# A DLRM tower: another order of Grams, gathers by units for half of the batch, and pair products packed in three blocks

### What is the reference?

```python
# 512 samples, 26 tables of 1000 to 125000 rows x 128, one dense vector of 128
e = stack([tbl_f[ids[:, f]] for f in range(26)], axis=1)          # 512 x 26 x 128
combined = concatenate([e, r_dense_x[:, None, :]], axis=1)        # 27 vectors a sample
z = einsum('bfd,bgd->bfg', combined, combined)[:, triu_i, triu_j] # 351 pairs
h = relu(concatenate([z, r_dense_x], axis=1) @ W_top1 + b_top1)   # 479 -> 512
h = relu(h @ W_top2 + b_top2)                                     # 512 -> 256
y = h @ W_top3                                                    # 256 -> 1
```

### Which lines change?

The third tile is gathered by units too. A Gram and some other work now take turns in `ORDER`, and the first Gram comes ahead of turn 7. The pairs of tiles 0 to 2 are split in two halves of output blocks. Columns of the Gram are dealt to the four quarters with a stride, and its four empty rows and one empty column hold second copies of five hot vectors (copied in `xt` by ScalarE, in place of memsets), so that the 351 pairs fit in three blocks of 128; the fold takes three masked copies in place of one.

```diff
-WHOLE_TILES = TILES - 1
+WHOLE_TILES = TILES // 2
-FOLDS = PER // 2
-FOLDED = PER - FOLDS
+PACKED = ((0, 5, 6), (1, 2), (3, 4))
+FOLDED = len(PACKED)
+TWICE = (FIRST_HOT + 1, FIRST_HOT + 2, FIRST_HOT + 3, FIRST_HOT + 5, FIRST_HOT + 6)
+TWICE_PIECES = ((0, 3), (3, 5))
+L1_DVE, L1_ACT = (0, 2), (1, 3)
-ORDER = (... ("turn", 7), ("gram", 0), ("dense", 0), ("gram", 1), ("gram", 2), ("turn", 8), ("turn", 9), ("gram", 3),
-         ("gram", 4), ("pairs", 0), ("turn", 10), ("gram", 5), ("layer 2", 0), ("turn", 11), ("gram", 6), ("layer 3", 0),
-         ("turn", 12), ("gram", 7), ("dense", 1), ("turn", 13), ("pairs", 1), ("turn", 14), ("layer 2", 1),
-         ("gram", 8), ("layer 3", 1), ("turn", 15), ("gram", 9), ("gram", 10), ("turn", 16), ("gram", 11), ("dense", 2),
-         ("turn", 17), ("gram", 12), ("pairs", 2), ("turn", 18), ("gram", 13), ("layer 2", 2), ("turn", 19), ("gram", 14),
-         ("layer 3", 2), ("gram", 15), ("dense", 3), ("pairs", 3), ("layer 2", 3), ("layer 3", 3))
+ORDER = (("gram", 0), ("turn", 7), ("gram", 1), ("turn", 8), ("gram", 2), ("turn", 9), ("gram", 3),
+         ("gram", 4), ("dense", 0), ("pairs a", 0), ("turn", 10), ("gram", 5), ("pairs b", 0), ("turn", 11), ("gram", 6),
+         ("layer 2", 0), ("turn", 12), ("gram", 7), ("layer 3", 0), ("gram", 8), ("dense", 1), ("pairs a", 1), ("turn", 13),
+         ("gram", 9), ("pairs b", 1), ("turn", 14), ("gram", 10), ("layer 2", 1), ("turn", 15), ("turn", 16), ("gram", 11),
+         ("layer 3", 1), ("turn", 17), ("gram", 12), ("dense", 2), ("pairs a", 2), ("pairs b", 2), ("turn", 18),
+         ("gram", 13), ("layer 2", 2), ("turn", 19), ("gram", 14), ("layer 3", 2), ("gram", 15), ("dense", 3),
+         ("pairs", 3), ("layer 2", 3), ("layer 3", 3))
 def move_gram(copy, n, quads):
-                width = VECTORS if q == QUADS - 1 else ROWS
-                    src = ps_g[ROWS * q:ROWS * q + width, ...][:, :, :, q * COLS + r * PER:q * COLS + (r + 1) * PER]
+                    src = ps_g[ROWS * q:ROWS * (q + 1), ...][:, :, :, q * COLS + r:(q + 1) * COLS:QUADS]
 # gpsimd
-            pool.memset(xt[:, 0:BATCH // 2, VECTORS:ROWS], 0.0).then_inc(pads_zeroed, 1)
-            t = WHOLE_TILES
+            for t in range(WHOLE_TILES, TILES):
 ...
 # tensor: gram
-                if t == WHOLE_TILES:
-                    pe.wait_ge(xt_dve, chunks_to(LAST_CHUNK + 1 + u, 0))
-                    pe.wait_ge(xt_act, chunks_to(LAST_CHUNK + 1 + u, 1))
-                elif u == 0:
-                    pe.wait_ge(xt_dve, chunks_to((t + 1) * CHUNKS - 1, 0))
-                    pe.wait_ge(xt_act, chunks_to((t + 1) * CHUNKS - 1, 1))
+                if t >= WHOLE_TILES or u == 0:
+                    needed = t * CHUNKS + (1 + u if t >= WHOLE_TILES else CHUNKS - 1)
+                    pe.wait_ge(xt_dve, dve_to(needed))
+                    pe.wait_ge(xt_act, act_to(needed))
 # tensor: layer_1_pairs(t, blocks)
-                pe.wait_ge(z_dve, (t + 1) * UNITS)
-                pe.wait_ge(z_act, (t + 1) * UNITS)
-                for n in l1_order(t):
-                    for c in range(FOLDS, FOLDED):
-                        pairs(n, c)
                 pe.wait_ge(folded, (t + 1) * UNITS)
-                for n in l1_order(t):
-                    for c in range(FOLDS):
+                for n in blocks:
+                    for c in range(FOLDED):
                         last = pairs(n, c)
                     last.then_inc(l1_done, 1)
 # vector: fold
-                mask = second_sb[:, :, None, None].broadcast_to([P, FOLDS, QUADS, GPU])
-                dve.copy_predicated(samples[:, 0:FOLDS], mask, samples[:, FOLDED:PER]).then_inc(folded, 1)
+                take(slice(0, 1), slice(0, 1), slice(5, 6)).then_inc(half_folded, 1)
+                take(slice(1, 4, 2), slice(2, 4), slice(2, 5, 2))
+                dve.wait_ge(half_folded, n + 1)
+                take(slice(0, 1), slice(1, 2), slice(6, 7)).then_inc(folded, 1)
 # vector: after gram UNITS + 1
-                    dve.memset(xt[:, BATCH // 2:BATCH, VECTORS:ROWS], 0.0).then_inc(pads_zeroed, 1)
 # scalar: ahead of ORDER with 0, after gram UNITS + 1 with 1
+            def copy_twice(half):
+                act.wait_ge(hot_xt_dve, (TWICE[-2] - FIRST_HOT + 1) // 2)
+                act.wait_ge(hot_xt_act, HOT // 2)
+                samples = slice(half * BATCH // 2, (half + 1) * BATCH // 2)
+                for first, end in TWICE_PIECES:
+                    last = act.copy(xt[:, samples, VECTORS + first:VECTORS + end],
+                                    xt[:, samples, TWICE[first]:TWICE[first] + end - first])
+                last.then_inc(second_copies, 1)
```

More of the change, by code:

```diff
@@ L76 @@
 CHUNKS = len(CHUNK_STARTS) - 1
-LAST_CHUNK = WHOLE_TILES * CHUNKS
-ALL_CHUNKS = LAST_CHUNK + 1 + UNITS
+assert CHUNKS == 1 + UNITS
+ACT_FROM = TILES * CHUNKS
 EARLY = HOT - 1
@@ L83 @@
 L2_ORDER = (0, 2, 1, 3)
-ORDER = (*(("turn", k) for k in range(EARLY, 7)),
-         ("turn", 7), ("gram", 0), ("dense", 0), ("gram", 1), ("gram", 2), ("turn", 8), ("turn", 9), ("gram", 3),
-         ("gram", 4), ("pairs", 0), ("turn", 10), ("gram", 5), ("layer 2", 0), ("turn", 11), ("gram", 6), ("layer 3", 0),
-         ("turn", 12), ("gram", 7), ("dense", 1), ("turn", 13), ("pairs", 1), ("turn", 14), ("layer 2", 1),
-         ("gram", 8), ("layer 3", 1), ("turn", 15), ("gram", 9), ("gram", 10), ("turn", 16), ("gram", 11), ("dense", 2),
-         ("turn", 17), ("gram", 12), ("pairs", 2), ("turn", 18), ("gram", 13), ("layer 2", 2), ("turn", 19), ("gram", 14),
-         ("layer 3", 2), ("gram", 15), ("dense", 3), ("pairs", 3), ("layer 2", 3), ("layer 3", 3))
+L1_DVE, L1_ACT = (0, 2), (1, 3)
[6 more added lines that the diff above has]
+         ("pairs", 3), ("layer 2", 3), ("layer 3", 3))
 def pair_row(i, j):
@@ L97, in pair_row, with vector_at, places_of_pairs, place @@
     return i * VECTORS - i * (i + 1) // 2 + j - i - 1
-def labels_of_slots():
-    labels, firsts, half = {}, 0, VECTORS // 2
-    for r in range(QUADS):
-        for c in range(FOLDS):
[L107 to L120, removed]
+def vector_at(position):
+    return position if position < VECTORS else TWICE[position - VECTORS]
+def places_of_pairs():
+    options = {}
+    for row in range(ROWS):
+        for column in range(COLS):
+            i, j = vector_at(row), vector_at(column)
+            if i != j:
+                c, r = divmod(column, QUADS)
+                chunk = [f for f in range(FOLDED) if c in PACKED[f]][0]
+                options.setdefault((min(i, j), max(i, j)), []).append((row, r, chunk, c))
+    taken = {}
+    def place(pair, seen):
+        for row, r, chunk, c in options[pair]:
+            spot = (row, r, chunk)
+            if spot not in seen:
+                seen.add(spot)
+                if spot not in taken or place(taken[spot][0], seen):
+                    taken[spot] = (pair, c)
+                    return True
+        return False
+    for pair in sorted(options):
+        assert place(pair, set())
+    return taken
 def slot_tables(row_counts):
@@ L155, in build @@
         z = sb("z", [P, 2, PER, P])
-        second_sb = sb("second_sb", [P, FOLDS], I32)
+        second_sb = sb("second_sb", [P, 4], I32)
         w1p_sb = sb("w1p_sb", [P, FOLDED, H1])
@@ L198, in build @@
         rows_landed = [[sem(f"rows_landed_{t}_{c}") for c in range(CHUNKS)] for t in range(WHOLE_TILES)]
-        wide_landed = sem("wide_landed")
-        unit_landed = [sem(f"unit_landed_{u}") for u in range(UNITS)]
+        wide_landed = [sem(f"wide_landed_{t}") for t in range(TILES)]
+        unit_landed = [[sem(f"unit_landed_{t}_{u}") for u in range(UNITS)] for t in range(TILES)]
         ident_zeroed = sem("ident_zeroed")
@@ L203, in build @@
         ident_ready = sem("ident_ready")
-        pads_zeroed = sem("pads_zeroed")
-        z_zeroed = sem("z_zeroed")
+        half_folded = sem("half_folded")
+        second_copies = sem("second_copies")
         transposed = sem("transposed")
@@ L223, in chunk_slots, with by_act, dve_to, act_to @@
             return range(CHUNK_STARTS[c], CHUNK_STARTS[c + 1])
-        def chunks_to(k, parity):
-            return len([x for x in range(k + 1) if x % 2 == parity])
+        def by_act(k):
+            return k % 2 == 1 or k >= ACT_FROM
+        def dve_to(k):
+            return len([x for x in range(k + 1) if not by_act(x)])
+        def act_to(k):
+            return len([x for x in range(k + 1) if by_act(x)])
         wide_ids = ids_sb[:, 0:WIDE * TILES].rearrange("p (t w) -> p t w", w=WIDE)
@@ L232, in move_chunk @@
         def move_chunk(copy, k):
-            if k > LAST_CHUNK:
-                first = WHOLE_TILES * P + (k - LAST_CHUNK - 1) * UNIT
+            t, c = divmod(k, CHUNKS)
+            if t >= WHOLE_TILES and c:
+                first = t * P + (c - 1) * UNIT
                 return copy(xt[:, first:first + UNIT, FIRST_STREAMED:FIRST_HOT],
```

(124 more changed lines are left out.)

12 lines of the change are left out of this document (2 added, 10 removed).

### Where does the old version spend its time?

One profiled execution on the slowest core, in us unless ns is written; L12 is line 12 of the kernel. 1 busy time (PEld: TensorE's weight loads), 2 busy tenths in 40 slices (PEclk: granted clock), 3 DMA queues, 4 the chain that ended last, 5 costly groups with the idle time before them and its releaser, 6 DMA issues.

```text
span 117.5 us, 2521 instructions
## 1 busy us (share of the span) xinstructions
PE 107.1 (91%) x738; PEld 93.5 (80%) x738; DVE 85.8 (73%) x201; ACT 82.0 (70%) x200; POOL 73.1 (62%) x78
## 2 busy tenths in 40 slices
PE   5999999999999986599599999699999999996892
PEld 5867787787786864599589998599898999985890
DVE  6599979998998974078997589922498984859211
ACT  5299999999999980178973497803599862889031
POOL 6778777777777777777777767777767730000000
PEclk9999999999999999999999999999999999999999
DMA  2994573827455278941211211211211220000000
GB/s 52 280 211 100 159 203 85 224 62 207 98 186 194 79 228 270 311 121 46 66 47 51 68 46 46 71 46 51 68 46 51 64 53 0 0 0 0 6 0 1
DMA packets 6132, 11.45 MB, mean 97 GB/s; under 512 B 2308, under 2 KB 3589, under 8 KB 5990
## 3 DMA queue, kind: packets, MB, share of 16 engines
q1 hardware_dynamic: 3830, 6.61, 19.6%
q0 software_dynamic: 2272, 4.66, 14.1%
q10 hardware_dynamic: 16, 0.02, 0.0%
HBM read 11.27 MB, written 0.00 MB: 96 GB/s over the span
## 4 chain that ended last, share of the span: by engine, by line
PE 32%; POOL 27%; DVE 16%; issue 10%; ACT 6%; DMA 6%; POOLq 0%; DVEq 0%
POOL rows L346 21%; DVE z L258 14%; PE ps_m L475 12%; PE ps_g L455 10%; PE ps_m L500 6%; DMA rows<-streamed_table_dram,row_numbers 6%; ACT z L258 5%; POOL rows L351 4%; PE ps_t L432 2%; PE ps_t L475 2%; DVE z L556 1%; DVE xt L241 1%; POOL xt L338 1%; ACT xt L241 0%; DVE y L561 0%
## 5 line engine op out<-in xcount | busy, mean ns | idle before, releaser
L346 POOL DMA_INDIRECT rows<-streamed_table_dram,row_numbers x48 | 48.3, 1006 | 14.6 <-issue 14.6
L258 DVE COPY z<-ps_g 32x56 f32<-32x56 f32 x128 | 32.8, 256 | 11.1 <-PE ps_g L455 9.3
L258 ACT COPY z<-ps_g 32x56 f32<-32x56 f32 (+1 forms) x128 | 33.1, 258 | 10.0 <-PE ps_g L455 8.6
L455 PE MATMUL ps_g<-xt 128*123 128x112 f32 x256 | 30.0, 272 | 1.5 <-DVE xt L241 1.2
L455 PEld LDWEIGHTS ps_g<-xt 128*123 128x123 f32 x256 | 28.7, 187 | 2.2 <-DVE xt L241 1.4
L581 DVE TENSOR_TENSOR onehot<-ps_g,codes_sb 125x1024 fp32r<-125x1024 f32 (+1 forms) x16 | 23.0, 1479 | 1.3 <-PE ps_g L380 1.3
L398 PE MATMUL ps_m<-onehot,hi 125*128 125x512 f32 x64 | 18.6, 418 | 0.6 <-DVE onehot L581 0.4
L364 POOL DMA_INDIRECT rows<-streamed_table_dram,row_numbers x15 | 14.2, 947 | 4.6 <-issue 4.6
L655 ACT ACTIVATE distance<-ps_g,codes_sb 125x512 f32<-125x512 f32 x24 | 14.9, 702 | 2.6 <-PE ps_g L380 2.2
L398 PE MATMUL ps_m<-onehot,lo 125*128 125x512 f32 x64 | 15.9, 391 | 0.0
L475 PE MATMUL ps_m<-z,w1p_sb 128*128 128x128 f32 x112 | 13.7, 278 | 2.2 <-DVE z L258 2.0
(11 more groups left out here) (42 smaller groups left out, 87.1 us busy)
## 6 DMA issues: line engine op xcount, KB each, us to landing
table<-tbl_dram SPq DMA_DIRECT2D x8, 448.0 KB
rows<-streamed_table_dram SPq DMA_DIRECT2D x128, 0.5 KB
w1p_sb<-w_pairs_dram SPq DMA_DIRECT2D x1, 1024.0 KB, 8.1
rows<-streamed_table_dram,row_numbers POOLq DMA_INDIRECT x63, 2.5
w_sb<-w_dram SPq DMA_DIRECT2D x1, 512.0 KB, 6.9
table<-tbl_dram SPq DMA_DIRECT2D x8, 52.0 KB
rows<-r_dense_x_dram SPq DMA_DIRECT2D x1, 256.0 KB, 5.5
w1d_sb<-w_dense_dram SPq DMA_DIRECT2D x1, 256.0 KB, 2.9
```

What stands on the lines that cost most here:

```text
L258: last = copy(dst, src)
L346: pool.indirect_dma_start(out=rows[:, t, f, :], out_offset=None, in_=streamed_table, in_offset=bass.IndirectOffsetOnAxis(ap=row_numbers[:, ...
L455: last = pe.matmul(ps_g[0:GRAM_ROWS, n % 2, g // GPB, at:at + GROUP * COLS], vectors[:, b * ROWS:b * ROWS + GRAM_ROWS], xt[:, b:b + GROUP, ...
```

### What were the times without the change?

| | |
|---|---|
| time, median of 3 (lowest to highest) | 118.54 us (118.45 to 118.66) |
| profiled execution, its own time; its span | 119.3 us; 117.5 us |
| TensorE busy | 107.1 us, 91% |
| VectorE, ScalarE busy | 85.8 us, 82.0 us |
| GpSimd busy | 73.1 us, 62% |
| granted TensorE clock | full throughout |
| streamed gathers, issue to landing (median of 63) | 2.5 us |
| chain that ended last: PE, POOL, DVE, issue | 32%, 27%, 16%, 10% |

### What did the forecast say?

TensorE was taken as nearly full, VectorE close behind, with gathers limiting turn 17's gain to 3.6 us; VectorE's spacing eats about 0.4, so 118.54 - 3.2 = 115.3 us, range 113.9 to 117.6.

### What happened to the run time?

Run time went down by 1.3%.

| | before | changed |
|---|---|---|
| time, median of 12 | 118.34 us | 116.55 us |
| ratio, with its 95% interval | | 0.9872 (0.9835 to 0.9909) |
| profiled execution; its span | 119.3; 117.5 us | 116.61; 114.5 us |
| TensorE busy | 107.1 us | 104.1 us |
| VectorE, ScalarE busy | 85.8, 82.0 us | 86.6, 85.0 us |

The kernel became 1.3% faster by the ratio, 1.5 us (the medians stand 1.8 apart); 3.2 us had been forecast. The spans of the two profiled executions stand 3.0 us apart, twice what the ratio gives: the profiled execution of the kernel before was 0.8 us above the median of its own first three runs, and that of the changed kernel was an ordinary one.

What follows compares the result with a forecast made beforehand.

Steps and rivals of the forecast that it cites:

- the Gram first can start some 2.1 us earlier: At the front, the first Gram ahead of turn 7's 2.17 us gather wait starts at about 46.7, some 2.1 us earlier.
- The pair products: On TensorE each tile loses four of sixteen pair products, 0.96 us, and three tiles 2.9 us.
- The gathers as the limit at turn 17: At turn 17 GpSimd's gathers become the limit, the last landing at 88.1; turn 17 gains at most 3.6 us.
- the five microseconds of slack: On TensorE by turn 17, the earlier first Gram and 2.9 us of pair products give 5 us of slack.
- the work was forecast to stay the same: From turn 17 to turn 19 a dense part (1.0 us) comes in for the pairs' 0.96 us.
- The folds and the last tile: Each fold takes about 0.4 us more, twice on the last tile's path, cancelling that tile's 0.96 us from pairs.
- The way to a slower kernel that the forecast held for the strongest: Gram copies reading PSUM with stride four are 58 ns slower each, 9 us in all: 124 us; chance of slower 0.09.

### Why the forecast had the direction and twice the size

The kernel was forecast to go from 118.54 to 115.3 us, 3.2 less; measured were 1.5 less (ratio 0.9872, 0.9835 to 0.9909; the medians themselves stand 1.8 apart).

**What made it faster.** Neither half of the change does anything measurable by itself. With the packing of the pairs in three blocks alone the kernel took 117.75 us beside 117.79, with the new order and the gathers by units alone 117.84 beside 117.79 and again 117.89 beside 117.91; together they took 116.55 beside 118.34, and again 116.33 beside 117.91. The packing takes a quarter of the pair products off TensorE, makes VectorE's folds longer and lets no pair product run ahead of them, so in the old order TensorE waited for them: 4.7 us ahead of the pairs in place of 2.0. The new order removes these waits at three of four tiles, as it places a Gram and dense products between a fold and the pairs that read it; in exchange the dense products wait for `y`, the result of the tile before, 1.4 us in this stretch. The order alone pays nothing, for without the packing TensorE still has its old work to do, and the dense products of the first tile (0.97 us) now stand where nothing hides them. The stretch from Gram 4 to turn 19, read off the traces, shows all four cases: 43.12 us before, 43.14 with the packing, 42.76 with the order, 41.90 with both. From turn 19 to the end the change brings 0.1 to 0.2. Together that is 1.4 us; the ratios give 1.5, in the repeat 1.2, and 0.8 with turn 7 put back ahead of the first Gram.

One rival for a part of the gain stays open: the packing also makes the load of the pair weights smaller (768 KB for 1024). With the new order, the old packing and that smaller load the kernel took 117.52 us beside 117.91, by the ratios 0.7 us less than without the smaller load, though its stretch from Gram 4 to turn 19 was not shorter (42.78 us for 42.76). So the 0.9 us that the packing brings in that stretch, with the new order, are not the load's; some tenths ahead of it may be.

**The step that failed: "the Gram first can start some 2.1 us earlier", with the end moving along.** It put the first Gram ahead of the turn of four later vectors, which waited 2.17 us for a gather in the one profiled execution of the kernel before. That wait was long by the luck of that execution. In four other traces of kernels with turn 7 ahead of the first Gram it started at 46.05, 46.38, 47.01 and 47.04 us, not at 48.21; over all eight traces that show that gather's landing it came between 46.0 and 48.4 us. With only the first Gram moved ahead of turn 7 the kernel took 117.95 us beside 118.08 (ratio 0.9997, 0.9978 to 1.0016), and with turn 7 put back ahead in the changed kernel 116.57 beside 116.55. So the term is 0 within 0.3 us in the kernel before, and not 2.1; in the changed kernel the two ratios (0.9932 and 0.9872) leave some tenths open. The timed executions say the same: the span was 117.5 us when the kernel before was profiled, but 116.2 in the median of its timed executions and 116.1 with the Gram first. And even there not all of the 2.1 would have come through: the Gram started 2.1 us earlier in the trace of that run than in the profile of before, Gram 4 only 1.6, as VectorE's copies stand between. The hint stood in the profile of before: the profiled execution took 119.3 us, the median was 118.54, so a gain read off its longest wait had to be discounted. The same 3.2 taken from 119.3 gives 116.1, half a microsecond below what the changed kernel took when profiled, 116.61; the median did not have that wait.

**The pair products were sized rightly, and what stands against them was not.** Between Gram 4 and turn 19 the pair products of three tiles went from 10.99 us to 8.14, counted from their start to the start of what follows, 2.85 less; the forecast had 2.9. Two things ate more than half of it. Each Gram is slower by 0.07 us, as its weights have 128 columns for 123: 0.7 us for the ten Grams in the stretch, and with this width alone the kernel before took 118.27 us for 117.79 (ratio 1.0034), where shorter waits took up a part. The wider operand is a part of the change, and the forecast gave it no price. Dense 0, the dense products of the first tile (0.97 us), was moved from between Grams 0 and 1 to behind Gram 4; up there it had cost nothing, because Gram 4's start is set by VectorE's copies and the gathers (it waits 1.2 us for them in both kernels); behind it, it is work on the path. Two kernels with the packing and the old order show that it was free up there: from the start of turn 7 to Gram 4 the trace has 11.21 us with dense 0 in between and 11.21 with dense 0 moved behind Gram 4. What it costs behind Gram 4 was read off the traces and not tried alone. The waits in the stretch add up to the same 1.7 us before and after, but they are others: 1.4 us of them are now the dense products', for `y`, and 0.3 layer 2's, where the pairs had waited for folds. So 2.85 - 0.7 - 0.97 gives 1.2, as measured: 43.12 - 41.90.

**The gathers as the limit at turn 17: the right time by the wrong reason.** Forecast was 88.1, seen was 88.42. But the last gather was there at about 87.5 and nothing waited for it; TensorE came there no earlier, since it did not have the five microseconds of slack. The sum behind these five was wrong as well: it had all 2.9 us of pair products ahead of turn 17, where only two tiles' stand (1.9); what moves from ahead of it to behind it is dense 2. From turn 17 to turn 19 the work was forecast to stay the same, and it took 10.58 us for 10.10, with a wait of 0.50 for `y` ahead of dense 2. Of the 3.3 us that turn 17 came earlier, 1.6 were there at Gram 4 already, and so belong to the late gather of the one profiled execution.

**The folds and the last tile.** The fold's three instructions took 0.43 us for 0.27, so 0.16 more and not 0.4. The last tile's pairs waited 1.54 us for 0.84 before, and their products took 2.78 us for 3.68; the tail is 0.16 us shorter, where the forecast said that the two cancel.

**The way to a slower kernel that the forecast held for the strongest** was a slower read of PSUM with a stride of four. It did not happen: a Gram copy took 259 ns for 256 on VectorE, 261 for 258 on ScalarE.

### What carries over to other kernels?

Set the profiled execution's own time beside the median before taking a gain from one of its waits: a long wait for a DMA may belong to that execution alone, and a second trace of nearly the same kernel shows it. Where one engine's saving lengthens another's step, look for the order that hides the step in the same change; here each half was worth nothing measurable and both together 1.3%. And price moved work by the place that it leaves as well as by the one it gets: work that stood in the shadow of a wait was free there.

### What did the runs show of the hardware that was not expected?

A Gram's product is paced by the columns of its weights, not by its 112 moving columns: from record to record it took 107 ns at 123 weight columns and 112 ns at 128, 1.71 and 1.78 us for 16, and the pair products, with 128 weight columns and 128 moving ones, took 112 ns too. The Trainium skill, "TensorE: Matmul & The Clock Gate", section "LDWEIGHTS (loading the stationary operand)", puts a load's time in proportion to its columns at 1.2 columns a nanosecond, by an estimate 102.5 and 106.7 ns for these two: the trace agrees with the difference of 4 ns within its reading, and its pace is about 5 ns above each.

A gather took 2.5 us from issue to landing in the median, but much longer while the layer weights were being loaded, with up to 370 GB/s on the core. The view of the tile of gathered rows from 40 to 54 us, in the kernel before, in that with the new order and the old packing, and in the changed kernel's repeat:

```profile
DMA to landing us min/median/max: 2.4/3.7/6.8
...
DMA to landing us min/median/max: 2.5/3.2/7.2
...
DMA to landing us min/median/max: 3.0/3.5/6.3
```

In the eight traces that show the landing of the gather that turn 7 needs, issued at 41.1 to 41.6 us, it took from 4.6 to 7.2 us, 6.7 in the kernel before, so it landed anywhere between 46.0 and 48.4 us: a spread of 2.4 us, larger than the gain that was read off one of its values. Where it took 7.2 the first Gram stood ahead of turn 7, and TensorE did not wait for it. The Trainium skill, "DMA: Bandwidth & Descriptors", section "Latency and other measured facts", says that access to HBM is ten times slower under high load than in the mean (2 for 0.2 us). The traces agree in that the long landings fall into the busiest stretch, but no run here separates the load from other causes.
